# Transposed rows kept in other homes, shared units moved ahead of the routed pairs, and scatters issued in twos

**Profile.** The page is one execution under the profiler, slowest core; times in us unless marked ns, Lnnn a source line. Parts: engine busy times, 40 slices in busy tenths (PEclk is TensorE's granted clock), DMA queues, the critical chain, the costliest instruction groups (busy, mean ns, idle before and its releaser), DMA issues.

```text
span 1151.7 us, 22123 instructions
## 1 busy us (share of the span) xinstructions
PE 976.3 (85%) x6993; PEld 587.9 (51%) x6993; DVE 773.0 (67%) x1851; ACT 500.8 (43%) x825; POOL 373.2 (32%) x423
## 2 busy tenths in 40 slices
PE   3687996788888999899999999998999877998682
PEld 3556986663223444344444344443333555987551
DVE  6666766456778687686787777878682566766443
ACT  1122653330145565545665456554457322655230
POOL 5676635232600500003100022000201367646254
PEclk9777998887589999999999899999799868999796
DMA  9513544126110231301213003140000012555322
GB/s 303 161 49 102 172 137 119 53 83 144 46 30 17 63 91 26 69 3 48 72 42 85 3 12 106 44 85 3 1 3 3 1 41 69 172 148 150 94 53 62
DMA packets 84263, 85.39 MB, mean 74 GB/s; under 512 B 11732, under 2 KB 73444, under 8 KB 81700
## 3 DMA queue, kind: packets, MB, share of 16 engines
q1 hardware_dynamic: 50950, 55.28, 18.4%
q0 software_dynamic: 8192, 16.79, 5.3%
q10 hardware_dynamic: 25024, 12.06, 3.5%
HBM read 52.48 MB, written 37.45 MB: 78 GB/s over the span
## 4 chain that ended last, share of the span: by engine, by line
PE 47%; DMA 21%; issue 13%; DVE 11%; POOL 2%; ACT 2%; DVEq 2%; POOLq 1%; ACTq 0%; SPq 0%
PE banks L1578 10%; PE banks L1548 10%; DMA region_a<-sorted_y,pos 8%; PE banks L1561 8%; DMA region_c<-sorted_y,pos 8%; PE banks L1487 4%; PE banks L1474 4%; DMA sorted_x<-region_b,pos 3%; DVE nmax L1191 3%; PE banks L1551 2%; PE banks L1564 2%; ACT work L877 1%; PE banks L1376 1%; DVE work L1078 1%; PE banks L1607 1%
## 5 line engine op out<-in xcount | busy, mean ns | idle before, releaser
L877 ACT ACTIVATE work<-banks 128x1024 f32<-128x1024 f32 (+3 forms) x384 | 297.8, 811 | 276.6 <-PE banks L1564 203.3
L1191 DVE TENSOR_REDUCE nmax<-banks 128x1 f32<-128x512 f32 (+3 forms) x432 | 275.4, 667 | 64.1 <-PE banks L1548 35.2
L1548 PE MATMUL banks<-ks,qs 75*128 75x512 bf16 (+3 forms) x576 | 191.8, 361 | 30.5 <-DVE nmax L1191 14.9
L1078 DVE SCALAR_TENSOR_TENSOR work<-work,banks 128x512 f32<-128x512 f32 x156 | 106.8, 685 | 100.9 <-ACT work L758 67.0
L1578 PE MATMUL banks<-work,vaug 128*9 128x512 f32 (+3 forms) x1536 | 167.4, 509 | 0.0
L1561 PE MATMUL banks<-qs,ks 78*128 78x512 bf16 (+3 forms) x576 | 160.8, 342 | 2.9 <-ACT work L877 2.9
L1191 DVE TENSOR_REDUCE nmax_late_keys<-banks 128x1 f32<-128x384 f32 (+3 forms) x176 | 111.6, 642 | 63.2 <-PE banks L1551 57.2
L1548 PEld LDWEIGHTS banks<-ks,qs 75*128 75x128 bf16 x576 | 57.1, 101 | 187.3 <-DVE nmax L1191 91.6
L653 POOL DMA_INDIRECT sorted_x<-region_b,pos x128 | 127.3, 995 | 68.4 <-DMA sorted_x<-region_b,pos 47.2
L1487 PE MATMUL banks<-region_c,work 128*128 128x128 f32 x736 | 104.0, 287 | 31.9 <-DVE work L1078 31.9
L1487 PEld LDWEIGHTS banks<-region_c,work 128*128 128x128 f32 x736 | 94.7, 201 | 36.0 <-issue 33.1
(11 more groups left out here) (160 smaller groups left out, 1213.0 us busy)
## 6 DMA issues: line engine op xcount, KB each, us to landing
xld<-sorted_x SPq DMA_DIRECT2D x92, 128.0 KB
sorted_y<-ysb ACTq DMA_DIRECT2D x92, 128.0 KB
qs<-q_scr SPq DMA_DIRECT2D x36, 192.0 KB
ks<-k_scr SPq DMA_DIRECT2D x36, 192.0 KB
q_scr<-qp SPq DMA_DIRECT2D x20, 256.0 KB, 3.2
k_scr<-kp SPq DMA_DIRECT2D x12, 256.0 KB, 3.1
region_c<-q_scr SPq DMA_DIRECT2D x12, 192.0 KB
region_c<-k_scr SPq DMA_DIRECT2D x12, 192.0 KB
```

The costliest lines, as they stand in the source:

```text
L877: nc.scalar.activation(pT[s % 2][pair][:, :, 0:w], ps_s[pair][:, :, 0:w], ACT.Exp).then_inc(s_e, 1)
L1191: nc.vector.tensor_reduce(dst, ps_1[n % 2][:, 0:len(pieces) * w].rearrange("p (h j) -> p h j", j=w), axis=AXX, op=ALU.max, negate=True).th ...
L1548: last = mm(dst, qs[g][0:PASS1_ROWS, h, it * P:(it + 1) * P], ks[g][0:PASS1_ROWS, h, j0:j0 + w], start=True, stop=not diagonal)
```

**Old kernel.**

| what | value |
| --- | --- |
| median of 3 runs | 1154.41 us (1151.06 to 1154.48) |
| the profiled execution | 1153.4 us, span 1151.7 us |
| PE busy | 976.3 us (85%) |
| DVE busy | 773.0 us (67%) |
| ACT busy | 500.8 us (43%) |
| POOL busy | 373.2 us (32%) |
| POOL scatters, x128 | 127.3 us busy, 68.4 us idle before them |
| POOL gathers into region_a, x64 | 65.4 us busy, 63.2 us idle before them |
| POOL gathers into region_c, x64 | 60.7 us busy, 68.5 us idle before them |
| chain that ended last | PE 47%, DMA 21%, issue 13%, DVE 11% |

**Computes.**

```python
def _ffn(xn, rw, W1, W2):
    h = xn * rsqrt(mean(xn * xn) + RMS_EPS) * rw
    return silu(h @ W1) @ W2

def _L0_ffn_ref(x, ...):                 # 4096 rows, 14 routed + 2 shared experts
    gates = softmax(xf @ router_w)
    top_v, top_i = top_k(gates, 2)       # two experts of each row, weights normalised
    routed_out = sum over the two of gate * _ffn(xf, expert)
    shared = sum over 2 shared experts of _ffn(xf, expert)
    return routed_out + shared

x = x + 0.5 * _L0_ffn_ref(_layernorm(x), ...)
x = x + _L0_attn_ref(_layernorm(x), w_qkv, w_proj)   # causal, with a bias per head
x = x + 0.5 * _L0_ffn_ref(_layernorm(x), ...)
```

**Patch.** It does five things. The transposed rows of chunks 4 to 7 get homes of their own (`kp` and `oT`, which only attention uses), and the second transposes with their copies go. The first stage does 24 shared units ahead of the pairs and 8 behind them; the second keeps 16 and 16. The routed weights' scaling is spread over units 16 to 22 of the first stage. Of two scatters the first waits until both of the last two have landed, and the second goes without a wait. The first stage's group 0 gathers go into `xh`, 22 of them ahead of the statistics' powers and 10 behind, four of its eight additions come at the end, and the attention prologue's steps move to other pairs.

```diff
-SHARED = NH * CHUNKS // 2
+SHARED_OF = (NH * CHUNKS * 3 // 4, NH * CHUNKS // 2)
...
+SCALE_FROM = 16
...
-ADD_AT = [8, 9, 12, 13, 15, 16, 18, 19]
-STATS_PAIRS = [17, 18]
-NORMED_AT = 20
-PROLOGUE_PAIRS = [21, 22]
+ADD_AT = ([9, 10, 13, 14], [8, 9, 12, 13, 15, 16, 18, 19])
+GATHER_FIRST = 22
+STATS_PAIRS = [15, 16]
+NORMED_AT = 18
+PROLOGUE_PAIRS = [19, 20, 21, 22]
...
-Q_PARTS_FROM, K_PARTS_FROM = 1, 5
+Q_PARTS_FROM, K_PARTS_FROM = 0, 3
...
+        def got_rows(f, r, k, t):
+            if f == 0 and r == 0:
+
+                return xh[:, GT * (1 - t // BT) + BT * k + t % BT, :]
+            return got[r][:, k, t, :]
...
-        xT = [xT2[0][:, :], xT2[1][:, :], more_xT[:, 0:CHUNK], more_xT[:, CHUNK:2 * CHUNK]] + th
+        xT = [xT2[0][:, :], xT2[1][:, :], more_xT[:, 0:CHUNK], more_xT[:, CHUNK:2 * CHUNK],
+              kp_f[:, 0:CHUNK], kp_f[:, CHUNK:2 * CHUNK], oT[0][:, :], oT[1][:, :]]
...
                         n = MOVES * SCATTERS[GROUPS * f + r] + TOP_K * t + k
-                        if n >= MOVE_SEMS:
-                            pool.wait_ge(s_moved[n % MOVE_SEMS], 16 * (n // MOVE_SEMS))
+                        if n >= MOVE_SEMS and k == 0:
+                            for i in range(MOVE_SEMS):
+                                pool.wait_ge(s_moved[i], 16 * (n // MOVE_SEMS))
...
-            gather(0, 0)
+            gather(0, 0, 0, GATHER_FIRST)
             norm(0)
+            gather(0, 0, GATHER_FIRST)
...
+                    if f == 0 and n == SCALE_FROM:
+                        dve.wait_ge(s_wrt, 48)
                     shared_activations(n)
+                    if f == 0 and n >= SCALE_FROM:
+                        scale_weights(range(2 * (n - SCALE_FROM), min(2 * (n - SCALE_FROM + 1), E_ROUTED)))
...
-                        if (r, k) == (GROUPS - 1, PAIRS - 2):
-                            transposes(f, CHUNKS)
...
-                for m in range(SHARED):
-                    if m % NH == 0 and m // NH + 1 < GC:
-                        transposes(f, CHUNKS + m // NH + 1)
+                for m in range(late_units):
```

More of the change, by code:

```diff
@@ L50 @@
 ROUTED = GROUPS * PAIRS
-LATE = SHARED + ROUTED
 BLOCK = 4
@@ L301, in build @@
         vaug = sb("vaug", [P, BT, HEADS, VW])
+        oT = [sb(f"oT{i}", [P, HALF]) for i in range(2)]
+        xT = [xT2[0][:, :], xT2[1][:, :], more_xT[:, 0:CHUNK], more_xT[:, CHUNK:2 * CHUNK],
+              kp_f[:, 0:CHUNK], kp_f[:, CHUNK:2 * CHUNK], oT[0][:, :], oT[1][:, :]]
         late_rows = region_c[:, :, :].rearrange("p a n -> p (a n)").bitcast(BF16).rearrange(
@@ L312, in build @@
         mp = sb("mp", [GH * BT, PARTS, P], BF16)
-        oT = [sb(f"oT{i}", [P, HALF]) for i in range(2)]
         rden = sb("rden", [P, 4, GH])
@@ L655, in scatter, with gather @@
                             in_=xh_tile(r * GT + t), in_offset=None).then_inc(s_moved[n % MOVE_SEMS], 16)
-            def gather(f, r):
+            def gather(f, r, first=0, end=MOVES):
                 o = ffn[f]
-                for i in range(2):
-                    pool.wait_ge(o.ys[i], 16 + 16 * sum(q % 2 == i for q in range((r + 1) * PAIRS)))
+                if first == 0:
+                    for i in range(2):
+                        pool.wait_ge(o.ys[i], 16 + 16 * sum(q % 2 == i for q in range((r + 1) * PAIRS)))
                 for t in range(GT):
                     for k in range(TOP_K):
+                        if not first <= TOP_K * t + k < end:
+                            continue
                         n = MOVES * GATHERS[GROUPS * f + r] + TOP_K * t + k
@@ L667, in gather @@
                         nc.gpsimd.indirect_dma_start(
-                            out=got[r][:, k, t, :], out_offset=None, in_=sorted_y[r],
+                            out=got_rows(f, r, k, t), out_offset=None, in_=sorted_y[r],
                             in_offset=bass.IndirectOffsetOnAxis(ap=pos[r][:, k, t:t + 1], axis=0),
@@ L738, in transposed @@
                 act.wait_ge(o.xt, i + 1)
[L739 to L744, removed]
+                nc.scalar.activation(xT[i], ps_t[i % 2], ACT.Copy).then_inc(o.xts, 1)
             def exps(f, r):
@@ L753, in run_ffn @@
                 o = ffn[f]
+                shared = SHARED_OF[f]
+                late, late_units = shared + ROUTED, NH * CHUNKS - shared
                 def tanh(n):
@@ L763, in run_ffn @@
                 for c in range(GC, CHUNKS):
-                    act.wait_ge(o.u, RING + c - GC + 1)
                     transposed(f, c)
-                for n in range(SHARED_FIRST, SHARED):
+                for n in range(SHARED_FIRST, shared):
                     tanh(n)
@@ L774, in bring @@
                     act.wait_ge(o.pt, UNROLL * i + q0 + 1)
-                    act.wait_ge(o.h, SHARED + UNROLL * i + q0 - 1)
+                    act.wait_ge(o.h, shared + UNROLL * i + q0 - 1)
                     nc.scalar.activation(xTp[q0 % 2][:, :], ps_tp[q0 % 2][:, 0:2 * P],
@@ L781, in pair_tanh @@
                     q0 = r * PAIRS + k
-                    act.wait_ge(o.h, SHARED + UNROLL * i + q0 + 1)
+                    act.wait_ge(o.h, shared + UNROLL * i + q0 + 1)
                     nc.scalar.activation(th[q0 % 2], ps_h[q0 % 2], ACT.Tanh, scale=0.5).then_inc(o.t, 1)
@@ L786, in out_rows @@
                     q0 = r * PAIRS + k
-                    act.wait_ge(o.used, RING + SHARED + UNROLL * i + q0 + 1)
+                    act.wait_ge(o.used, RING + shared + UNROLL * i + q0 + 1)
                     act.wait_ge(o.ys[q0 % 2], 16 * (UNROLL // 2 * i + q0 // 2 + 1))
@@ L818, in run_ffn @@
                         store(r, 0, k)
-                        if (r, k) == (GROUPS - 1, PAIRS - 2):
-                            transposed(f, CHUNKS)
                         if prologue and r == GROUPS - 1 and k in PROLOGUE_PAIRS:
                             use(None, 0, PROLOGUE_PAIRS.index(k), START[PROLOGUE_PAIRS.index(k)][3])
-                for m in range(SHARED):
-                    if m % NH == 1 and m // NH + 1 < GC:
-                        transposed(f, CHUNKS + m // NH + 1)
-                    tanh(LATE + m)
+                for m in range(late_units):
+                    tanh(late + m)
                     if prologue and m < PROLOGUE_LATE:
@@ L954, in add_part @@
                     rows = xs[:, r * GT + t, :]
-                    nc.vector.scalar_tensor_tensor(rows, got[r][:, k, t, :], gates[r][:, k, t:t + 1],
+                    nc.vector.scalar_tensor_tensor(rows, got_rows(f, r, k, t), gates[r][:, k, t:t + 1],
                                                    rows, ALU.mult, ALU.add)
@@ L1107, in run_ffn @@
                         place(1, PLACE_AT.index(n))
+                    if f == 0 and n == SCALE_FROM:
+                        dve.wait_ge(s_wrt, 48)
                     shared_activations(n)
+                    if f == 0 and n >= SCALE_FROM:
+                        scale_weights(range(2 * (n - SCALE_FROM), min(2 * (n - SCALE_FROM + 1), E_ROUTED)))
                     if n % NH == 1 and n // NH > 1:
                         add_shared(n // NH - 1, (n // NH) * NH)
[L1111 to L1114, removed]
+                add_shared(shared // NH - 1, shared)
                 def pair_weights(r, i, k):
@@ L1122, in pair_weights @@
                     es = both % EXPERTS, both // EXPERTS
-                    dve.wait_ge(o.used, RING + SHARED + UNROLL * i + q0 - UNROLL + 1)
+                    dve.wait_ge(o.used, RING + shared + UNROLL * i + q0 - UNROLL + 1)
                     for a in range(2):
@@ L1131, in pair_activations @@
                     q0 = r * PAIRS + k
-                    dve.wait_ge(o.used, RING + SHARED + UNROLL * i + q0 - 1)
-                    activations(SHARED + UNROLL * i + q0, q0 % 2)
+                    dve.wait_ge(o.used, RING + shared + UNROLL * i + q0 - 1)
+                    activations(shared + UNROLL * i + q0, q0 % 2)
                 for r in range(GROUPS):
@@ L1146, in run_ffn @@
                         if r == GROUPS - 1:
-                            for i in range(TOP_K * BLOCKS):
-                                if ADD_AT[i] == k:
+                            for i in range(len(ADD_AT[f])):
+                                if ADD_AT[f][i] == k:
                                     add_part(f, 0, i)
@@ L1157, in run_ffn @@
                             normed(0)
-                for m in range(SHARED):
-                    shared_activations(LATE + m)
+                for m in range(late_units):
+                    shared_activations(late + m)
                     if m % NH == 1 and m >= NH:
-                        add_shared(GC + m // NH - 1, LATE + m // NH * NH)
+                        add_shared((shared + m) // NH - 1, late + m // NH * NH)
                     if prologue:
@@ L1168, in run_ffn @@
                             add_part(f, 1, i)
-                add_shared(CHUNKS - 1, LATE + SHARED)
+                add_shared(CHUNKS - 1, late + late_units)
```

(48 more changed lines are left out.)

**Effect.** Change in run time: +5.5%.

The changed kernel takes 1215.54 us (median of 10 runs, 1213.28 to 1221.4) against 1154.43 us (10 runs, 1144.81 to 1156.06) before: a ratio of 1.055, 95% interval 1.0524 to 1.0577. It is 61 us slower, and the forecast range ended at 1185.

What follows compares the result with a forecast made beforehand. The prediction took GpSimd's row moves to set the pace in both feed-forward stages. From 1154.4 us, plus 27 for the second stage and minus 8 for the first, it forecast 1173 us, range 1157 to 1185.

Steps and rivals of the forecast that it cites:

- the size of a two: Feed-forward scatters: two take 1.265 + 2.23 + 0.30 = 3.8 us in place of 2.53, 20 us more per group.
- how much later the first stage's pairs would end: First feed-forward stage: pairs start some 14 us late but end only 3 to 6 us later than before.
- why nothing hides the loss in the second stage: Second feed-forward stage: 16 shared units ahead of the pairs before and after, so gathers begin about 27 us later.
- The second stage: forecast 27 us more: Second feed-forward stage: later scatters delay the gathers, the 120 us behind their start stay unchanged; plus 27 us.
- The first stage: forecast 8 us less: First feed-forward stage: pairs end 3 to 6 us later, fewer units behind them save time; net minus 8 us.
- The shorter tail: First stage behind the pairs: 8 units for 16 save about 24 of 49 us; key parts take half back.
- The strongest way to the other side: Scatters land about 1.2 us after starting, twos cost little, first stage's halved tail gives 20 us: 1140 us; faster 0.12.

**Why the prediction was wrong.**

**The main cause.** The scatters in twos, where the first of two waits until both scatters before it have landed and the second goes without a wait, are the whole loss. With the old wait, for the scatter two places ahead, put back and all else left changed, the kernel took 1140.4 us, 13 us under the kernel before; with the twos alone added to the kernel before, it took 1236.7 us, 83 us over it. GpSimd needs 1.26 us to issue a scatter (0.96 busy, 0.30 between two) and a scatter lands 2.23 us after its start. The old wait asks for a landing just when GpSimd has finished issuing the one between, so the landing was hidden: 2.53 us for two. With the new wait GpSimd stands idle through the landing of every second scatter: 4.25 us for two. The landing is a latency and not work of GpSimd: it is busy 3.6 us less in all, and stands idle 101 us longer before the scatters. Two steps of the forecast failed: the size of a two, and how much later the first stage's pairs would end.

The Trainium skill says in "DMA: Bandwidth & Descriptors", section "Anatomy of one DMA — SWDGE (gpsimd) path", that most of a DMA's fixed time of about 2.0 us is the confirmation that the last byte has landed, and that it hardly scales with size. The 2.23 us of a 64 KB scatter here agree with such a figure; how they divide is not seen in these traces.

**The direction, and why nothing hides the loss in the second stage: right.** The prediction said that the second feed-forward stage has no new work in front of the pairs, that the scatters of both groups would end so late that its gathers start later, and that the 120 us behind them would not change. Counted from the stage's first scatter, the gathers start 41 us later, and from the first gather to the end it is 124.6 us, before 125.9.

**The size of a two: this term was too small.** The prediction took 1.265 + 2.23 + 0.30 = 3.8 us for two scatters; the trace has 4.25. The first two terms were right, and the third was the gap between two scatters neither of which stands waiting. Where the next scatter does stand waiting for both of two semaphores, 0.76 us pass from the landing to its start. The code has two waits there, one for each semaphore, and the chain shows an entry of GpSimd's sequencer on their line, followed by 0.72 us. With all scatters on one semaphore, so that one wait does for both landings, the gap was 0.27 us, the two took 3.77 us, and the kernel took 1187.7 us in place of 1215.5. So 28 of the 75 us that the twos cost come from the wait in two parts, and 47 from giving up the overlap. The two parts alone do not make the 0.5 us: in the kernel before, a gather with three waits in front of it started 0.26 us behind the landing that the first of them asks for, and 0.75 us where it was the second. In the twos it is the second; the other order was not tried.

The Trainium skill says in "Perfetto Trace Analysis", section "Identifying Dependency Chains", that an instruction which waits for several engines may have semaphore instructions with the further conditions put in ahead of it. The conditions here are two semaphores of GpSimd's own transfers, each with its wait in the kernel, and the trace agrees as far as it goes: an entry of the sequencer stands between the landing and the scatter with two waits, and is missing with one.

**The second stage: forecast 27 us more, measured 40 more.** From its first scatter to the end it was 226.0 us and is 266.0. With one wait in front of each two it took 251.4 us, 25.4 more than before, so with twos of the size forecast the 27 would have been nearly right. Part of that is luck: the forecast had the scatters of both groups lose 40 us and 13 of them hidden, while with one wait they lost 33.8 us (124.4 from the first to the last in place of 90.6), of which some 8 were hidden. The old scatters did not keep their 1.265 us in the second group, beside the pairs' loads and stores: over the stage they left every 1.44 us. In the changed kernel it is 2.22 us ((1085.08 - 945.49) / 63), and there too they are slower in the second group: 2.28 us, against 2.15 in the first.

**The first stage: forecast 8 us less, measured 17 more at attention's first matmul.** The step that failed is that the pairs would start 14 us later and yet end only 3 to 6 us later, as the second group would no longer stand waiting on gathers. It put at nothing another wait: the second group's first load cannot start before the 64th scatter has landed, and TensorE stood 21.8 us waiting for it. The pairs' first product starts 20.8 us later than before (122.46 against 101.71), and the pairs end 29.3 us later. With twos of the size forecast (one semaphore) it starts 13.8 us later, as forecast, but TensorE still stands 14.9 us before the second group, the pairs end 14.9 us later, at 235.5 us in place of 220.6, and attention's first matmul starts 2.7 us later than before. The shorter tail was judged rightly: 24 us less of shared units, half of it given back by the k rows, was the forecast, and from the last pair's activation to attention's first matmul it is 37.5 us in place of 49.7.

The two stages make 17.1 + 40.0 of the 59.8 us by which the span grew. The other 2.7 us lie between attention's first matmul and the second stage's first scatter; their cause stays open.

**The strongest way to the other side** was a landing of some 1.2 us, which would have let the time fall to 1140 us. In the quiet stretch of the first stage the landing is 2.23 to 2.24 us, before and after, with the twos alone and with one semaphore. A time of 1140 us came all the same, with the old wait put back and for another reason: the parts of the change other than the twos bring 13 us.

**What to carry to other kernels.**

A rolling wait for the transfer two places ahead and a wait for the last two before the next two keep the same number in flight at most, but only the first overlaps every landing with the issue of the next transfer; before grouping, compare the landing (2.23 us here) with the time to issue one (1.26 us). Idle time before an instruction that carries the same small value over and over (0.30 us) can hide a wait that just fits. Where an engine must stand until several transfers have landed, let them count one semaphore and wait once, for the full sum of all that are in flight. Work that is moved in front of a wait helps only up to the next one: eight more shared units covered part of the first group's scatters, and TensorE then stood 21.8 us before the second group.

**What the runs showed of the hardware.**

- Two waits in front of an indirect DMA on GpSimd's queue, the second of them the one that was really waited for, cost 0.5 us each time: 0.76 us from landing to start with two, 0.27 with one. Over 128 scatters, half of them with waits, that was 28 us of the kernel's time.
- It was not the number of waits alone: a gather with three waits in front of it started 0.26 us behind the landing that the first wait asks for, and 0.75 us behind the one that the second asks for (second stage of the kernel before, groups 0 and 1).
- In the quiet stretch of the first stage a scatter's landing took 2.23 to 2.24 us from its start, whether another scatter was issued 1.26 us ahead of it or behind it. Before, the scatter that starts at 58.26 us lands where GpSimd's issue of the next one ends (58.26 + 2.53 - 0.30 = 60.49), so that the old kernel's waits cost nothing in this stretch, by a margin too small for these traces to show.
